# Sorting layer 1's experts of a four-layer decoder by pair of expert groups

### Which function is being tuned?

```
s = sigmoid(x2 @ Wg.T);  g = s.reshape(T, 4, 4)
_, gidx = top_k(g.max(axis=-1), 2)                 # two groups
masked = where(group_mask, g, -inf).reshape(T, 16)
_, idx = top_k(masked, 4)                          # four experts of these eight
w = 2.5 * s[idx] / sum(s[idx])
for e in range(16):
    we = sum(weights * (indices == e))             # zero where e isn't chosen
    h = silu(x2 @ W1[e].T + b1[e]) * (x2 @ W3[e].T + b3[e])
    y = y + (h @ W2[e].T + b2[e]) * we[:, None]
x = x + tanh(g_ffn[1]) * y                         # x2 is the LayerNorm of x
```

### Which lines change?

Layer 1's tokens are sorted by the *pair* of groups that they chose (6 pairs), and each tile of 256 tokens of a pair goes through the 8 experts of its two groups.

- **Route in the mixing.** A class `PairRoute` is called inside `l1_mix`, whose pipeline grows from 3 to 15 further iterations (`LAG = 15`, so 31 in all). In iteration i: on DVE `route.stats` of group i - 4, and every fourth iteration one part of the choice for a chunk of 16 tiles (`choose_groups`, `candidates`, `choose_experts`, `place`: 34 steps, each waiting for the one before); on POOL the route's rstd and two small operations of group i - 4, ahead of the mixing's own rstd, and at the end of the iteration four scatters of group i - 14 (128 normalised tokens and 8 weights each, 544 B per row); on ACT `apply`, `z_out`, `logits_out`; on PE transposes of z and the gates, in bank 6, which the mixing gives up for a corner of bank 5.
- **`l1_experts`** in place of `l1_ffn`: counts by one matmul, a table on DVE (which pair, which two groups, which row each of the 37 tiles has), 6 pad writes; then for each tile SP loads w1 and w3 with biases of its two groups (2 x 528 KB, ring of 3), and its rows (ring of 5). PE makes plain fp32 products: w1 and w3 of 256 columns, w2 in two pieces of 128 tokens. ACT makes silu only. DVE adds b3 and multiplies (`hid`), and adds w2's result into `acc`. POOL has nothing to do. Only w2 and b2 are loaded ahead.
- **Result.** `acc` of each tile is stored in DRAM; layer 2's attention gathers it (`GatheredRows`, four DMAs of 128 rows per group) and DVE adds it to x.

```
 @gpsimd, l1_mix
-                straight_on(lambda i, h: ln.pool_rstd(pool, i),
-                             lambda i, h, nxt: ago(i, -1, lambda g: ln.pool_rstd(pool, g)), 3)
+                def main(i, h, nxt):
+                    ago(i, 4, lambda g: route.pool_rstd(pool, g))
+                    ago(i, -1, lambda g: ln.pool_rstd(pool, g))
+                    route.pool_scatter(pool, i - 14)
+                straight_on(lambda i, h: ln.pool_rstd(pool, i), main, LAG)
...
 @vector, l1_mix
                     ago(i, -1, lambda g: stats(g, 1 - h))
                     ago(i, 0, lambda g: rows(g, h))
+                    ago(i, 4, lambda g: route.stats(v, g))
                     ago(i, -1, lambda g: apply(g, 1 - h))
...
+                    route.choose_groups(v, i - 10)
+                    route.candidates(v, i - 11)
+                    route.choose_experts(v, i - 12)
+                    route.place(v, i - 13)
+                straight_on(front, main, LAG)
...
+    def pool_rstd(self, pool, i):
+        ln = self.ln
+        reuse(pool, self.z_done, i * G)
+        ln.pool_rstd(pool, i)
+        pool.wait_ge(ln.rstd_done, i + 1)
+        pool.tensor_tensor(self.shift[:, :], ln.mv[:, :, 0], ln.rstd[:, :], ALU.mult).then_inc(self.shift_half, 1)
+        pool.wait_ge(self.shift_half, i + 1)
+        pool.tensor_scalar(self.shift[:, :], self.shift[:, :], -1.0, None, ALU.mult).then_inc(self.shift_done, 1)
...
 l1_experts, @sync
+                def load_weights(j):
+                    for k in range(2):
+                        g = sp.value_load(tile_group[0:1, k, j:j + 1], min_val=0, max_val=L1_GROUPS - 1)
+                        if k == 0 and j >= WR:
+                            sp.wait_ge(made_h, (j - WR + 1) * EX)
+                            sp.wait_ge(hid_done, (j - WR + 1) * EX)
+                        sp.dma_start(w13[:, j % WR, k], dram["l1_w13"][bass.ds(g, 1), :, :].rearrange("a p f -> (a p) f"))\
+                            .then_inc(w13_in[j % WR], DMA)
...
+                for j in range(WR):
+                    load_weights(j)
+                sp.wait_ge(padded, E * DMA)
+                sp.wait_ge(pairs.scattered, TILES * DMA)
+                for j in range(3):
+                    load_rows(j)
...
 l1_experts, @tensor
+                def hidden(m):
...
+                    reuse(pe, hid_done, m - HB + 1)
+                    for part in range(2):
+                        c = (part * PER + n) * P
+                        mm = pe.matmul(bank[1 + m % HB][:, part * TP:(part + 1) * TP], w13[:, j % WR, k, c:c + P], x_t[:, j % 2],
+                                       start=True, stop=True)
+                    mm.then_inc(made_h, 1)
...
 GatheredRows
+    def vector(self, v, i):
+        x = self.chip.x_all
+        v.wait_ge(self.landed[i % 2], (i // 2 + 1) * G * DMA)
+        v.tensor_tensor(group_of(x, i), self.rows[:, i % 2], group_of(x, i), ALU.add).then_inc(self.joined, 1)
```

More of the change, by code:

```diff
@@ L1071, in l1_mix @@
         tiles = lambda ap: ap.rearrange("p (t d) -> p t d", t=G)
+        route = PairRoute(ph, chip, pairs, x_done)
+        LAG = 15
         with nc.Block() as block:
@@ L1095, in main @@
                     ago(i, -2, lambda g: load_x(g, h))
+                    if i == 2:
+                        route.load(sp)
                     if i == 4:
@@ new lines, in l1_experts @@
+        w2, b2p = ahead.tensors
+        steps, numbers = ph.sb("steps", [P, TILES // 2]), ph.sb("numbers", [P, NT])
+        base, ones, spots = pairs.base, pairs.ones, pairs.spots
+        full, n_tiles, ends = ph.sb("full", [P, E, TILES // 2]), ph.sb("n_tiles", [P, E]), ph.sb("ends", [P, E])
+        past, tile_e, before = ph.sb("past", [P, NT, E]), ph.sb("tile_e", [P, NT]), ph.sb("before", [P, NT])
+        kind, from3, from5 = ph.sb("kind", [P, NT]), ph.sb("from3", [P, NT]), ph.sb("from5", [P, NT])
@@ new lines, in output @@
+                def output(m):
+                    j, e = divmod(m, EX)
+                    k, n = divmod(e, PER)
+                    pe.wait_ge(hid_done, m + 1)
+                    if m % 2 == 0:
+                        reuse(pe, added, (m // 2 - 1) * 4)
+                    for t in range(2):
+                        c = (m % 2 * 2 + t) * D
+                        mm = pe.matmul(bank[5 + m // 2 % 2][:, c:c + D], hid[:, m % HK, t * P:(t + 1) * P],
+                                       w2[:, bass.ds(groups[j][k], 1), n, :].rearrange("p a d -> p (a d)"), start=True, stop=True)
+                    mm.then_inc(made_y, 1)
@@ L1686, in _, with next_step @@
-                over_groups(front, main, v)
+                v.wait_ge(w_in, 2 * DMA)
+                made = 0
+                def next_step(instruction):
+                    nonlocal made
+                    made += 1
+                    instruction.then_inc(table, 1)
+                    v.wait_ge(table, made)
+                v.wait_ge(counted, 1)
+                total = bank[7][:, 0:E]
+                v.tensor_tensor(pad_row[:, :], total, base[:, :], ALU.add).then_inc(listed, 1)
+                next_step(v.tensor_tensor(full[:, :, :], steps[:, :].unsqueeze(1).to_broadcast([P, E, TILES // 2]),
+                                          total.unsqueeze(2).to_broadcast([P, E, TILES // 2]), ALU.is_lt))
@@ L1689 @@
+                for m in range(LAST):
+                    make_hidden(m)
+                    if m % 2 == 1 and m >= 3:
+                        add_pair((m - 3) // 2)
+                add_pair(LAST // 2 - 1)
 class Gathered:
```

760 lines of the change are left out of this document (456 added, 304 removed).

### What did one profiled run look like?

How to read it: one execution, slowest core, us unless ns; L and a number is a source line. 1 busy time by engine, 2 the same in 40 slices (tenths; PEclk the granted TensorE clock), 3 DMA queues, 4 the chain that set the end, 5 groups by cost and what they waited for, 6 DMA issues and landing times. The chain is left out here.

```text
span 2953.1 us, 62336 instructions
## 1 busy us (share of the span) xinstructions
PE 2366.2 (80%) x21304; PEld 1850.7 (63%) x21304; DVE 1916.8 (65%) x6257; ACT 1404.6 (48%) x2509; POOL 1294.7 (44%) x1382
## 2 busy tenths in 40 slices
PE   4788799598699999999788888339993788878676
PEld 1455522388587788788556666339992466657665
DVE  7788577687567666776559787610002688864588
ACT  1666244232565665566367565214341566645232
POOL 4455178310455455454401344733333666535611
PEclk6888799688899999999889898669996899979888
DMA  7200011420000000000110010112221111100001
GB/s 205 92 19 16 33 43 47 137 76 26 2 1 1 0 0 0 1 1 1 42 52 13 28 34 23 42 49 69 72 71 52 46 38 41 29 3 9 7 22 36
DMA packets 125815, 109.15 MB, mean 37 GB/s; under 512 B 15436, under 2 KB 105702, under 8 KB 124648
## 3 DMA queue, kind: packets, MB, share of 16 engines
q1 hardware_dynamic: 106600, 80.52, 9.0%
q0 software_dynamic: 8192, 16.79, 2.0%
q10 hardware_dynamic: 10752, 8.39, 0.9%
HBM read 70.52 MB, written 35.13 MB: 36 GB/s over the span
## 5 line engine op out<-in xcount | busy, mean ns | idle before, releaser
L1391 POOL TENSOR_TENSOR l1ffn_hid<-l1ffn_act 128x512 f32<-128x512 f32 x256 | 330.3, 1293 | 343.2 <-ACT l1ffn_act L1532 304.7
L1673 DVE SCALAR_TENSOR_TENSOR l1ffn_acc<-bank,l1ffn_w,l1ffn_acc 128x128 f32<-128x128 f32 x960 | 269.4, 343 | 150.2 <-PE bank L1476 140.7
L1476 PEld LDWEIGHTS bank<-l_w_ahead,l1ffn_hid 128*128 128x128 f32 x2048 | 265.3, 191 | 69.3 <-issue 50.5
L1476 PE MATMUL bank<-l_w_ahead,l1ffn_hid 128*128 128x128 f32 x2048 | 271.7, 276 | 38.9 <-DVE l1ffn_acc L1673 38.5
L1529 ACT ACTIVATE l1ffn_act<-scores,l1ffn_b 128x512 f32<-128x512 f32 x256 | 176.1, 688 | 204.7 <-PE scores L221 204.6
L2764 DVE COPY l2ffn_y<-bank 128x512 f32<-128x512 f32 x34 | 23.5, 691 | 243.5 <-PE bank L2669 243.5
L2317 ACT ACTIVATE l_probs_t<-bank 128x512 f32<-128x512 f32 x256 | 139.2, 595 | 85.9 <-PE bank L236 85.9
L2385 DVE TENSOR_REDUCE l_top<-scores 128x16 f32<-128x1024 f32 x128 | 155.1, 1212 | 34.6 <-PE scores L2216 33.2
L219 PE MATMUL scores<-l1ffn_z_high,l1ffn_w_high 128*128 128x512 f32 x384 | 173.6, 452 | 0.0
L2636 POOL COPY l2ffn_w_now<-l_w_ahead 128x512 f32 x136 | 83.4, 613 | 189.3 <-PE scores L2659 181.3
L2388 DVE TENSOR_TENSOR l_probs<-scores,l_top 128x1024 f32<-128x1024 f32 x128 | 156.7, 1225 | 13.4 <-PE bank L236 0.5
(11 more groups left out here) (445 smaller groups left out, 6139.2 us busy)
## 6 DMA issues: line engine op xcount, KB each, us to landing
l2ffn_xs<-scratch_l_in SPq DMA_DIRECT2D x136, 64.0 KB, 1.8
scratch_l_out<-l2ffn_y SPq DMA_DIRECT2D x34, 256.0 KB, 2.3
x_all<-scratch_x SPq DMA_DIRECT2D x32, 256.0 KB, 5.0
l_ctx_t<-in_ctx_t SPq DMA_DIRECT2D x32, 256.0 KB, 2.9
l_w_ahead<-in_l_w SPq DMA_DIRECT2D x3, 2048.0 KB, 12.4
x_all<-in_x SPq DMA_DIRECT2D x16, 256.0 KB, 5.9
l0mix_ctx<-in_ctx SPq DMA_DIRECT2D x16, 256.0 KB, 6.0
scratch_x<-l0mix_x_out ACTq DMA_DIRECT2D x16, 256.0 KB, 3.6
```

The costliest lines, as they stand in the source:

```text
L1391: pool.tensor_tensor(hid[:, e % K], act1[:, e % K], act3[:, e % K], ALU.mult)\
L1476: mm = pe.matmul(bank[5 + k][:, t * D:(t + 1) * D], hid[:, e % K, t * P:(t + 1) * P], w2[:, e, :], start=True, stop=True)
L1673: mm = v.scalar_tensor_tensor(out=acc[:, t, :], in0=y, scalar=w[:, h, t, e:e + 1], in1=before, op0=ALU.mult, op1=ALU.add)
```

### How fast was the old version?

| | us |
|---|---|
| median of 3 runs (2958.07 to 2960.27) | 2958.49 |
| profiled execution, its own time | 2954.87 |
| its span in the trace | 2953.1 |
| layer 1 mixing (in the span) | 551 to 744 |
| layer 1 experts | 744 to 1456 |
| layer 2 attention | 1457 to 1946 |
| layer 2 feed-forward | 1949 to 2232 |

### Did it help?

The kernel now needs 2.6% less time.

| | before | after |
|---|---|---|
| median, us | 2959.38 (4 runs) | 2881.44 (4 runs, 2877.42 to 2886.08) |
| ratio, 95% interval | | 0.9736 (0.9719 to 0.9753) |
| profiled execution, its own time | 2954.87 | 2882.93 |
| its span | 2953.1 | 2881.2 |

The changed kernel is 2.6% faster, 78 us by the medians and 72 us by the two profiled executions. Forecast were 2875 us and -83. A difference of a few us between two totals can come from there, so a stage is better compared from its own start.

A forecast was written before the change was run, and what follows sets the result against it. The prediction took layer 1's experts to be bound by PE and mixing's loop by DVE. Its terms, +69 + 72 - 244 + 2.6 + 17.6 = -83 us, took 2958.5 to 2875 us, range 2832 to 2940.

The forecast's parts named there:

- A: Layer 1's mixing: the added route lengthens the DVE-bound loop and adds chunks of choice, +69 us (bounds +40, +140).
- The trap in POOL's order: Mixing: POOL's rstd waits for the route's statistics, delaying DVE's `l1mix_e`; with DVE's added statistics +47 us over 11 iterations.
- the first part: Opening on what bounds the kernel: estimated 14.4 us per mixing group, so 113 us hold 7.8 groups.
- rival 2: Mixing: TensorE falls to its lower clock and PE becomes the bound, about +70 us, 2945 us in all; chance 0.13.
- B: From the last mixing result to the first expert matmul: 95.5 us in place of 23.9, +72 (bounds +60, +85).
- its named terms (2.4, 4.9, 6 and 15): Start of the experts' stage: constants 2.4 us, table 4.9, six pad writes at 1.0 each, 3.2 MB of weights 15.
- C: Layer 1's experts, bound by PE: 37 tiles at 11.8 us plus 9, 446 us for 689.7, -244.
- Neither DVE: Experts: rival that DVE or latency bounds them, 13 us per tile, +44, 2919 us in all; chance 0.05.
- nor the weights: Experts: rival that weights come late, below 95 GB/s; at 80 GB/s +177, 3052 us in all; chance 0.08.
- D: End of layer 1's experts: the last store must land, +2.6 us.
- E: Layer 2's attention: first four gathers and an add +7.6 us, then one DVE add per group +10 (bounds 0, +16).

The follow-up runs named there:

- Run 1: Changed kernel with POOL's two calls exchanged, so the mixing's own rstd comes ahead of the route's: 2840.92 us, ratio to before 0.9607.
- run 4: Changed kernel with each weight load of the experts done twice, the second into a spare buffer, the tile waiting for both: 2888.19 us in a single run.
- run 2: Changed kernel without the gather in layer 2's attention and its addition to x: 2853.44 us, ratio to before 0.9655.
- run 6: Changed kernel with POOL issuing the first four gathers of layer 2's attention ahead of its wait for the bias: 2871.19 us, ratio to before 0.9716.
- run 7: Changed kernel with layer 2's 4 MB of weights ahead asked for in group 4 of the attention instead of group 1: 2876.21 us, ratio 0.9730.
- Run 5: Kernel of run 1 with the route's parts closer together and LAG = 13: 2843.58 us, ratio to before 0.9617.

### Why was the prediction right, and where it was off?

**A, mixing: right, +72.4 for +69.** The trap in POOL's order was forecast as a gap of 3.6 us in place of 0.67, eleven times; it is 3.67, eleven times. The seven plain iterations take 14.8 us each in place of 10.2, so 4.55 more where 4.3 stood, and for eleven iterations 50 where 47 stood. The first chunk takes 12.6 us where 13.2 stood (its four iterations take 71.7 us against 4 x 14.8), and the tail with the second one adds 7.3, so 20 for the 22 of both. The rest, 2.4 us, is in the first group's start: 2.3 of it lie ahead of the mixing, where the code is the same, and are no cost of the change. Without them A is +70. Run 1 shows that the wait, and nothing behind it, was the cost.

**A wrong number that did no harm.** The prediction says that a group took 14.4 us and that 113 us hold 7.8 of them. The x_all writes are 10.2 us apart before the change (607.48, 617.69, 627.86), so 113 us hold eleven, as the eleven waits in the earlier trace rows already said. The step is in the first part, where the period was not read from two like rows. It didn't enter the sum, which counts iterations and not periods, but it entered rival 2: PE's work per group is 104.0 x 0.83 / 11 = 7.8 us at full clock, not 11. With the additions, 24 x 0.11 at most, it is 10.5, and at the lower clock 21, still more than the 14.8 that an iteration took. (Worked out the same way from the window after, 96.3 x 0.73 / 7.65 = 9.2, so 18 at the lower clock.) So the rival asked for a clock that stays at its lower level. It fell a third of the way there, from 0.83 to 0.73, and PE wasn't the bound: DVE waited 4.0 us for its scores against 42.0 us for POOL. Why it fell no further is open.

**B, between: right as a sum, +71.9 for +72, by terms that cancel.** Left at the last x_all were 48 scatters and not 44, but they went on at once (815.31) and not after 7.4 us, so the last one starts at +62.5 for 65 to 66. The next stage begins 7.4 us later, not 4.0 as in layer 2; why it is longer is open. From there to the first expert product it takes 25.9 us where 27.5 was forecast: 10.8 us to the first weight load, 12.0 for weights and first rows, and 3.1 for the transposes and the bias product ahead of the first expert product. For the last part the forecast leaves half a microsecond, and its named terms (2.4, 4.9, 6 and 15) make 28.3 and not 27 up to the first rows. The transfers ran at 306 GB/s; the forecast's 15 us came from 210 GB/s in a window of the mixing where the DMA engines were 61% busy, so it was no limit of the queue. (That window moved 5.3 MB, not 2.) That the whole came within 0.1 us is luck. The estimate by the figure of the Trainium skill ("DMA: Bandwidth & Descriptors", "Anatomy of one DMA — SWDGE (gpsimd) path"), about 9 us for the weights, was as far off on the other side; the page gives the figure for transfers that GpSimd issues, and these were SyncE's.

**C, experts: right, -245.5 for -244.** PE's timeline, from one expert to the next:

```profile
1000.29 1.03 PE L1750 MATMUL scores<-l1ffn_x_t,l1ffn_w 128*128 128x256 f32 x4
1001.16 0.61 PE L1762 MATMUL bank<-l_w_ahead,l1ffn_hid 128*128 x4
1001.61 1.03 PE L1750 MATMUL scores<-l1ffn_x_t,l1ffn_w 128*128 128x256 f32 x4
```

The w1 and w3 products start every 1.31 us on average, as summed: the prices of the earlier trace rows held for another stage. A tile takes 11.94 us for 11.8, with PE busy 99.8%. Over 37 tiles that is 5 us more than forecast, and the 9 us for the start and the last latencies were 2, so a part of the agreement is luck too. Neither DVE (288 of 420 us) nor the weights (run 4) came near.

**D and E: too low by 9 us; this is the term that was mis-sized.** At the start the term was 7.6 for the gathers (its parts, 3 x 1.26 + 2.53 and an add of 0.75, make 7.1) and it is 12.4 by run 2. The prediction took the gather's price from the earlier trace rows, in a steady stage, and did not ask what POOL does in its own program before the first gather: it waits for the bias (8.3 us, run 6), and 4 MB of weights are in the queues just then (4.7 us more until the rows land, run 7). Both lie partly beside the stage's own set-up, so their sum isn't what they cost; run 6 gave back 11.5 us at the start. In the groups the term was 14 x 0.7 and it is 13.3 by run 2, 0.89 for each of the 15 groups behind the first: at 0.69 us an add is 10.4 of it, so nothing of the adds was hidden, and 3 us remain that they do not explain.

The miss between -83 and the spans' -72 is 11 us: 9 of it here, 3.4 in A (2.3 of them ahead of the mixing), less 1.5 in C.

### What carries over to other kernels?

When a second, similar job is put into a pipelined loop, look in each in-order queue for the place where the *old* loop's critical instruction now stands behind one that waits for the *new* job's data: here the order of two calls on an engine that was 12% busy cost 40 us, and exchanging them gave it back. Run 5 fell into the same trap again: a long piece drawn together on one engine delays what another one waits for. A price read from a steady stage holds for the steady stage; for the first use of a stage, follow the issuing engine's program from the barrier, and look at what else is in the queues. Take a loop's period from two like rows before any rival is computed from it. And compare a stage from its own start: the stages ahead of it moved by up to 6.7 us between executions of the same code.

### What did the runs show of the hardware?

- Weight loads of 516 KB from SyncE flowed at 306 GB/s over 12 us with TensorE idle, and at 199 GB/s over 390 us beside matmuls without a gap in them (run 4). With 4 MB of weights in loads of 2 MB under way, a window of 4 us shows 432 GB/s. The prediction had taken 210.
- Such a burst delays small indirect gathers: rows of four gathers in a row landed 7.4 us after the last one's start beside it, and 2.7 us without it (run 7).
- TensorE's mean granted clock in mixing, between 600 and 700 us, was 0.83 before, 0.74 with a gap of 3.7 us on DVE in each iteration, and 0.85 with the gap gone and the same work (run 1). The levels are 1.2 and 2.4 GHz, so these are mixtures. The plain iterations took 10.2, 14.8 and 10.9 us. Of these 100 us DVE was busy for 87.6, 67.9 and 91.9, and in the second case it waited for POOL for another 25.7, so the time followed DVE.
- Scatters and gathers of 128 rows that POOL issues in a row start 1.26 us apart: 0.95 us and 0.30 us of issue, behind the mixing (877.52 and 876.26) as within it (737.56, 738.82 and 740.09 in run 5).
